# Hypernetwork pieces one attention round later, with reordered first products, last roundings, last score and adapter, on 8 cores

## The diff under test

First products: the first quarter is multiplied for tiles 0 and 1 together, `first_ups`, all that needs the first half of its weights before anything that needs the second half. For it GpSimd makes the first low part, and ScalarE rounds tile 1's activations before it rounds the second half of the weights. Roundings: the last quantised tile is rounded on VectorE. Rounds of attention: each hypernetwork piece comes one round later (piece 12 is left for stage C), the piece of round 6 goes into round 7, and the last score goes ahead of a transpose. The transpose of the natural rows moves from round 4 to round 2. `base_in` is loaded after the pieces, into another room, and the base of the adapter's weights is made in stage C. At the end of stage C and in the adapter some products, a transpose, a copy and the conditioning of tile 2 change places.

```diff
-HYPER_AT_B, HYPER_AT_C = {b: 4 + b for b in range(NB)}, {1: 13, 3: 14, 5: 15}
+HYPER_AT_B, HYPER_AT_C = {b: 3 + b for b in range(1, NB)}, {0: 12, 1: 13, 3: 14, 5: 15}
...
+        (wa_hi, wa_lo), (km1, q1, o0, o1, hy_more, nat), (base_in,) = shared(
             "up_pad",
             [(n, [P, QUARTERS, DC, 2 * QW], F32R) for n in ("wa_hi", "wa_lo")],
             [("km1", [P, 2, DC * BS, L], F32), ("q1", [P, DC * BS, 2, L], F32)]
-            + [(n, [P, DC, BT], F32) for n in ("o0", "o1")] + [("hy_more", [P, 2, 2, 512], F32), ("nat", [P, TILES, 2, D], F32)])
+            + [(n, [P, DC, BT], F32) for n in ("o0", "o1")] + [("hy_more", [P, 2, 2, 512], F32), ("nat", [P, TILES, 2, D], F32)],
+            [("base_in", [P, 4, D], F32)])
         (ones, ident_bf, absmax, q_step, q_inv, y_scale, part_max, abs_sum, w_scale, w_rec,
-          gelu, quant, q_t, wd_q, base_in, _, condw_in, _, prod_01, a_hi, a_lo), (_, wc_raw), (wc_hi, wc_lo) = shared(
+          gelu, quant, q_t, wd_q, _, condw_in, _, prod_01, a_hi, a_lo), (_, wc_raw), (wc_hi, wc_lo) = shared(
             "ffn_pad",
...
-                sp.dma_start(base_in[:, :, :], w_base).then_inc(base_ld, 16)
...
+                sp.wait_ge(score_done, NB)
+                sp.dma_start(base_in[:, :, :], w_base).then_inc(base_ld, 16)
...
+                pool.wait_ge(up_hi_made, 1)
+                pool.tensor_tensor(wa_lo[:, 0, 0], up_in(0, 0), wa_hi[:, 0, 0].bitcast(F32), ALU.subtract).then_inc(up_lo_first, 1)
                 split_a(1)
...
                 up_high(0, 0)
                 a_high(0)
+                a_high(1)
                 up_high(0, 1)
-                a_high(1)
...
                 hyper_out(3)
-                quants(3)
                 queries_out(0)
...
                     if b >= 1:
                         turned_out(b - 1)
+                    if b == 7:
+                        hyper_out(HYPER_AT_B[6])
                     exponent(b)
...
-                    hyper_out(HYPER_AT_B[b])
-                    if b == 4:
+                    if b not in (0, 6):
+                        hyper_out(HYPER_AT_B[b])
+                    if b == 2:
...
-                hyper_out(12)
+                hyper_out(11)
...
                 results_out(0)
-                results_out(1)
                 bias_up(2)
                 relu(2)
+                results_out(1)
...
                 a_scale(0)
-                split_up(0, 0)
+                a_scale(1)
                 dve.wait_ge(a_hi_made, 1)
                 dve.tensor_tensor(a_lo[:, 0], a_h[0], a_hi[:, 0].bitcast(F32), ALU.subtract).then_inc(a_lo_dve, 1)
-                a_scale(1)
                 split_up(0, 1)
...
                 quantise(3)
+                dve.wait_ge(round_done, TILES)
+                dve.wait_ge(q_turned, 2)
+                dve.tensor_scalar(quant[:, 1], prod[3], MAGIC, None, ALU.subtract).then_inc(quant_last, 1)
...
                         a_residual(3)
-                        dve.wait_ge(base_ld, 16)
-                        for i in range(2):
-
-                            step(dve.scalar_tensor_tensor(out=base[:, i], in0=base_in[:, 2 * i + 1], scalar=0.1,
-                                                          in1=base_in[:, 2 * i], op0=ALU.mult, op1=ALU.add))
-                        assert steps[0] == BASE_STEPS
...
+                    if m == 7:
+                        dve.wait_ge(base_ld, 16)
+                        for part in range(2):
+                            dve.scalar_tensor_tensor(out=base[:, part], in0=base_in[:, 2 * part + 1], scalar=0.1,
+                                                     in1=base_in[:, 2 * part], op0=ALU.mult, op1=ALU.add).then_inc(base_made, 1)
...
                 layer_norm(2)
+                d_condition(2)
+                layer_norm(3)
+                d_condition(3)
                 whole_weights(1, 1, 1)
-                layer_norm(3)
-                d_condition(2)
-                d_condition(3)
...
                         if t == 0 and q < 2:
-                            pe.wait_ge(up_lo_dve, DC * q + c + 1)
+                            pe.wait_ge(up_lo_dve, DC * q + c)
...
-                def first_up():
+                def first_ups():
 
                     hi, lo = ([w[:, 0, c] for c in range(DC)] for w in (wa_hi, wa_lo))
-                    pe.wait_ge(a_hi_made, 1)
                     pe.wait_ge(up_hi_made, 1)
-                    pe.matmul(a_u[0][:, :], a_hi[:, 0, 0], hi[0], start=True, stop=False)
-                    pe.wait_ge(up_lo_dve, 1)
-                    pe.matmul(a_u[0][:, :], a_hi[:, 0, 0], lo[0], start=False, stop=False)
+                    for t in range(2):
+                        pe.wait_ge(a_hi_made, t + 1)
+                        pe.matmul(a_u[t][:, :], a_hi[:, t, 0], hi[0], start=True, stop=False)
+                        pe.wait_ge(up_lo_first, 1)
+                        pe.matmul(a_u[t][:, :], a_hi[:, t, 0], lo[0], start=False, stop=False)
+                        pe.wait_ge((a_lo_dve, a_lo_pool)[t], 1)
+                        pe.matmul(a_u[t][:, :], a_lo[:, t, 0], hi[0], start=False, stop=False)
                     pe.wait_ge(up_hi_made, 2)
-                    pe.matmul(a_u[0][:, :], a_hi[:, 0, 1], hi[1], start=False, stop=False)
-                    pe.wait_ge(a_lo_dve, 1)
-                    for c in range(DC):
-                        pe.matmul(a_u[0][:, :], a_lo[:, 0, c], hi[c], start=False, stop=False)
-                    pe.wait_ge(up_lo_dve, DC)
-                    pe.matmul(a_u[0][:, :], a_hi[:, 0, 1], lo[1], start=False, stop=True).then_inc(a_up_done, 1)
+                    for t in range(2):
+                        pe.matmul(a_u[t][:, :], a_hi[:, t, 1], hi[1], start=False, stop=False)
+                        pe.matmul(a_u[t][:, :], a_lo[:, t, 1], hi[1], start=False, stop=False)
+                        pe.wait_ge(up_lo_dve, 1)
+                        pe.matmul(a_u[t][:, :], a_hi[:, t, 1], lo[1], start=False, stop=True).then_inc(a_up_done, 1)
 
                 def quants_turn(t):
-                    pe.wait_ge(quant_done, t + 1)
+                    if t < TILES - 1:
+                        pe.wait_ge(quant_done, t + 1)
+                    else:
+                        pe.wait_ge(quant_last, 1)
...
                 warm_up(1)
-                for q in range(QUARTERS):
+                first_ups()
+                for q in range(1, QUARTERS):
                     for t in range(2):
-                        if (t, q) == (0, 0):
-                            first_up()
-                        else:
-                            up(t, q)
+                        up(t, q)
                 conditions()
...
                 for b in range(NB):
+                    score(b)
                     if b == 7:
                         b_turn_back(0)
-                    score(b)
                     if b == 0:
                         values(0)
                         a_down(3)
                     if b >= 1:
                         turn_probs(b - 1)
+                    if b == 7:
+                        hyper(HYPER_AT_B[6])
                     if b == 2:
                         b_turn(1)
                     if b >= 2:
@@ -1461,15 +1475,15 @@
                         values(1)
                     if b == 6:
                         b_out(0)
-                    hyper(HYPER_AT_B[b])
+                    if b not in (0, 6):
+                        hyper(HYPER_AT_B[b])
                     if b == 2:
+                        natural_turn()
                         keys(1)
-                    if b == 4:
-                        natural_turn()
                 c_turn(0)
                 turn_probs(7)
                 attend(6)
-                hyper(12)
+                hyper(11)
                 attend(7)
...
-                for M in (last - 2, last - 1):
-                    c_down(M, 0)
+                c_down(last - 2, 0)
                 for M in (last - 6, last - 5, last - 4):
                     c_down(M, 1)
+                c_down(last - 1, 0)
                 c_down(last, 0)
                 for M in range(last - 3, last + 1):
                     c_down(M, 1)
@@ -1506,11 +1520,11 @@
                 d_down(1)
                 d_straight(0)
                 d_up(0)
+                d_turn(2)
                 d_straight(1)
-                d_up(1)
-                d_turn(2)
                 d_turn(3)
                 d_down(2)
+                d_up(1)
                 d_down(3)
                 d_straight(2)
                 d_up(2)
```

More of the change, by code:

```diff
@@ L55 @@
 C_NORM, C_AG, C_AB, C_AA, C_FG, C_FB, C_FA, C_LIN = range(8)
-CT_STEPS, BASE_STEPS = 5, 7
+CT_STEPS = 5
 SLOTS = 4
@@ L148, in build @@
             "ring_pad", [("ring", [P, SLOTS, PIECE], F32)], [("wd", [P, NB, D], F32), ("wu", [P, NB, D], F32)])
-        (wa_hi, wa_lo), (km1, q1, o0, o1, hy_more, nat) = shared(
+        (wa_hi, wa_lo), (km1, q1, o0, o1, hy_more, nat), (base_in,) = shared(
             "up_pad",
```

(12 more changed lines are left out.)

## What the kernel has to compute

```python
# x (64, 64, 256), cond (64, 64)
# A: gated feed-forward with quantised down projection
h = x * ((cond @ norm_w.T + 1)[:, None] * rsqrt(mean(x*x) + 1e-6))
val, gate = split(h @ up_w.T)                      # up_w (2048, 256)
h = val * gelu(gate)                               # (.., 1024)
x = round_to_127ths_of_row_max(h) @ ternary(down_w).T + x
# B: attention, 16 heads of 16, all 64 tokens of a sequence
h = (cond @ gamma_w.T) * rmsnorm(x) + cond @ beta_w.T
x = x + (cond @ alpha_w.T) * (softmax(q k^T / 4) v @ W_o.T)
# C: SwiGLU of 1024, again between conditioned norm and alpha
x = x + alpha * (silu(h @ gate_w.T) * (h @ hidden_w.T) @ out_w.T + out_b)
# layer norm with a conditioned bias
x = (layernorm(x) * weight + bias + tanh(cond @ lin_w.T + lin_b)) * weight + bias
# D: adapter whose weights a hypernetwork makes for each sequence
Wd_b = Wd + 0.1 * (cond @ Wdd.T + bdd).reshape(-1, 128, 256)   # Wdd (32768, 64)
Wu_b = Wu + 0.1 * (cond @ Wdu.T + bdu).reshape(-1, 256, 128)
x = x + relu(x @ Wd_b.T + bd) @ Wu_b.T + bu
```

## Baseline

| | |
|---|---|
| three runs | 144.4, 142.0, 141.71 us (median 142.0) |
| profiled execution, its own time | 143.15 us |
| span of its slowest core (core 3) | 141.4 us; the other cores 137.7 to 139.3 |
| mean granted TensorE clock of core 3 | 0.988 of full speed; other cores 0.998 to 1.000 |
| busy: PE, PEld, DVE, ACT, POOL | 131.2, 95.8, 84.1, 82.1, 51.7 us |
| chain that ended last | PE 61%, ACT 11%, DVE 11%, DMA 6%, issue 4%, POOL 3% |
| HBM read, written | 29.39 MB, 2.64 MB |

### One profiled run, no edit

One profiled execution on the slowest core, in us unless ns is written; L12 is line 12 of the kernel. 1 busy time (PEld: TensorE's weight loads), 2 busy tenths in 40 slices (PEclk: granted clock), 3 DMA queues, 4 the chain that ended last, 5 costly groups with the idle time before them and its releaser, 6 DMA issues.

```text
span 141.4 us, 3008 instructions; the slowest of 8 cores (137.7 to 141.4 us)
## 1 busy us (share of the span) xinstructions
PE 131.2 (93%) x1146; PEld 95.8 (68%) x1146; DVE 84.1 (59%) x182; ACT 82.1 (58%) x170; POOL 51.7 (37%) x75
## 2 busy tenths in 40 slices
PE   6948999999998989999999988999999999989982
PEld 2415776766855676557656645887979899979661
DVE  0055577869979235756239585781655439997730
ACT  4118666699348996986698467643334343244361
POOL 4005398400020000849547720134145458650600
PEclk9997799999999999999999999999999999999999
DMA  4899999995799999999999999996003691000012
GB/s 103 179 295 329 229 373 355 306 309 198 213 285 311 285 366 350 297 385 318 318 387 331 378 292 339 302 267 173 14 15 59 188 370 45 0 0 0 17 64 74
DMA packets 9263, 32.23 MB, mean 228 GB/s; under 512 B 1360, under 2 KB 4192, under 8 KB 6432
## 3 DMA queue, kind: packets, MB, share of 16 engines
q1 hardware_dynamic: 8928, 31.49, 70.7%
q10 hardware_dynamic: 320, 0.54, 1.6%
HBM read 29.39 MB, written 2.64 MB: 227 GB/s over the span
## 4 chain that ended last, share of the span: by engine, by line
PE 61%; ACT 11%; DVE 11%; DMA 6%; issue 4%; POOL 3%; ACTq 0%; DVEq 0%
PE bank_h L1167 7%; DMA ring<-w_up 6%; PE bank_pair L76 4%; PE bank_pair L78 3%; PE bank_pair L77 3%; PE bank_pair L1234 3%; PE bank_g L1282 3%; PE bank_o L76 3%; PE bank_p L1244 2%; PE bank_o L77 2%; ACT quant L554 2%; PE bank_o L78 2%; PE bank_u L76 2%; PE bank_p L78 2%; PE bank_p L76 2%
## 5 line engine op out<-in xcount | busy, mean ns | idle before, releaser
L493 POOL TENSOR_TENSOR act_lo<-act_f,act_hi 128x256 fp32r<-128x256 f32 x15 | 11.8, 791 | 24.0 <-ACT act_hi L719 24.0
L1167 PE MATMUL bank_h<-ring,small 128*32 128x512 f32 x128 | 16.9, 601 | 0.0
L485 POOL TENSOR_TENSOR wc_lo<-wc_raw,wc_hi 128x1024 fp32r<-128x1024 f32 x6 | 14.1, 2361 | 6.5 <-ACT wc_hi L572 4.4
L719 ACT ACTIVATE act_hi<-act_f 128x256 fp32r<-128x256 f32 x16 | 6.7, 418 | 11.5 <-DVE act_f L997 11.5
L407 POOL TENSOR_SCALAR mean_sq<-sumsq 128x2 f32<-128x2 f32 x6 | 1.2, 195 | 32.6 <-ACT xn L521 32.1
L929 DVE TENSOR_REDUCE s_max<-bank_pair 128x8 f32<-128x512 f32 x8 | 5.5, 690 | 9.3 <-PE bank_pair L1234 9.3
L76 PE MATMUL bank_pair<-h_hi,wc_hi 128*128 128x256 f32 x32 | 9.3, 292 | 0.8 <-issue 0.8
L76 PE MATMUL bank_p<-h_hi,wc_hi 128*128 128x256 f32 x32 | 9.1, 284 | 0.1
L77 PE MATMUL bank_pair<-h_lo,wc_hi 128*128 128x256 f32 x32 | 8.9, 278 | 0.0
L77 PE MATMUL bank_p<-h_lo,wc_hi 128*128 128x256 f32 x32 | 8.9, 277 | 0.0
L78 PE MATMUL bank_pair<-h_hi,wc_lo 128*128 128x256 f32 x32 | 8.9, 277 | 0.0
(11 more groups left out here) (229 smaller groups left out, 391.2 us busy)
## 6 DMA issues: line engine op xcount, KB each, us to landing
ring<-w_hyper SPq DMA_DIRECT2D x16, 1024.0 KB, 13.4
wc_raw<-w_ffn SPq DMA_DIRECT2D x3, 1024.0 KB, 12.5
ring<-w_up SPq DMA_DIRECT2D x3, 512.0 KB, 11.0
ring<-w_down SPq DMA_DIRECT2D x1, 1024.0 KB, 16.3
wb<-w_attn SPq DMA_DIRECT2D x1, 1024.0 KB, 18.9
adapter_weights<-hy_out SPq DMA_DIRECT2D x16, 64.0 KB, 9.4
adapter_weights<-hy_more SPq DMA_DIRECT2D x16, 64.0 KB, 6.0
nat<-natural_rows SPq DMA_DIRECT2D x2, 512.0 KB, 10.7
```

Source lines behind the costliest of these rows:

```text
L485: pool.tensor_tensor(wc_lo[:, i, cols], wc_raw[:, i, cols], wc_hi[:, i, cols].bitcast(F32), ALU.subtract).then_inc(ffn_lo_made, 1)
L493: pool.tensor_tensor(act_lo[:, m], act_f[:, m % 2], act_hi[:, m].bitcast(F32), ALU.subtract).then_inc(act_lo_made, 1)
L719: act.activation(act_hi[:, m], act_f[:, m % 2], ACT.Identity).then_inc(act_hi_made, 1)
L1167: ins = pe.matmul(bank_h[32 * j:32 * (j + 1), :], cond2[:, :], slot_of(HYPER_PIECE[k])[:, j * 512:(j + 1) * 512], start=True, stop=True)
```

## On the chip

Run time went down by 1.3%.

The changed kernel took 140.44 us (median of four, 139.74 to 140.51), the kernel before beside it 142.99 us (141.71 to 144.4); the ratio is 0.987, 95% interval 0.9835 to 0.9905. In a second comparison with more executions it was 0.9897 (0.9867 to 0.9927), and there the kernel before had a median of 141.38 us, so the first time of before, 142.0 us from three runs, was on the high side. The change is faster by 1.0 to 1.3%, about 1.5 us of 141.4.

The account below looks back on a forecast made before the run. TensorE was taken to bound the kernel, busy for 131.2 of 141.4 us. The terms 1.5 + 0.44 + 0.3 + 0.5 = 2.7 us took 142.0 to 139.3 us, range 137.8 to 141.2.

Parts of the forecast that it names:

- the first term: Start of the kernel: third product begins at about 13.6 instead of 15.14 us, worth 1.5 us.
- TensorE bounds the kernel: Whole kernel: TensorE is busy 131.2 of 141.4 us, so only its idle time or slow clock can be won.
- First products, 1.5 us: Start: tile 1's three products with the first half of the weights fill TensorE's 2.09 us idle gap, saving 1.5 us.
- Last rounding, 0.44 us: Before the first score: rounding leaves ScalarE's queue ahead of the queries, so the score's 0.44 us wait goes.
- Last round of attention, 0.3 us of 1.03 idle: Last attention round: the score and delayed pieces cover part of 1.03 us idle, counted as 0.3 us.
- End of stage C and adapter, 0.5 us of 0.87 idle: Two stretches at the kernel's end: 0.38 + 0.49 = 0.87 us idle, of which 0.5 us is counted.
- The pieces bring nothing by themselves: Attention rounds: moving pieces and base gains nothing itself, but gives loads room so the start's gain meets no wait.
- The way to be slower: Rounds to stage D: late pieces and adapter weights cost about 3 us beyond the start's gain, 143 to 145 us.

## Looking back

### Why the time was in the range and the first term was not

The forecast was 139.3 us, 137.8 to 141.2; the changed kernel took 140.44 us. The range reaches nearly to the 141.4 us of the unchanged kernel, so that to lie in it says little; the terms say more.

The measured gain of 1.0 to 1.3% has one main cause: the last rounding moved to VectorE and the new order of products at the end of stage C and in the adapter. Put into the kernel before alone, these took the span of a core, in the mean over all cores, from 138.62 to 137.66 us, where the full change reached 137.23, and gave a ratio of 0.9923. The new first products add 0.3 to 0.5 us in the mean of the cores; alone they moved the time by nothing that can be measured (ratio 1.000, 0.9953 to 1.0048).

- *TensorE bounds the kernel and only idle time or a slow clock can be won*: held. It was busy 93% of the span before and after, and the steps that became shorter are those in which its waits changed.
- *First products, 1.5 us, by the first half of the weights being multiplied for two tiles while the second half lands*: this is the step that failed. It was read from the slowest core of one execution, where the second half landed so late that TensorE stood still for 2.09 us and then ran 3.5 us at a granted clock of 0.52; from first to third product took 6.94 us. On the other seven cores of that same trace the second half came in time or up to 0.5 us late, and the step took 3.69 to 4.44 us. The median of the eight cores fell by 0.4 us only (3.80 to 3.37). In two profiled executions of the changed kernel the step took 2.9 to 3.0 us on eight of 16 cores, where the low parts were ready in time, against 3.7 us at best before. On the other eight it took 3.3 to 4.1 us, as the second matmul waited up to 0.5 us for the low part that GpSimd makes, or the third product up to 0.4 us for the one on VectorE. The change with the first products alone put back to their old order had cores 0.51 us later in the mean, and 0.35 us on the slowest. So the term was worth about 0.4 us in the mean of the cores, not 1.5, and on the slowest core it is not resolved: four earlier executions of the full change had a median of 138.65 us there, those with the old first products 138.35. Two of 53 further executions of the kernel before had such a low clock on a core (0.988 in its mean), as had one of eight of the change with the old first products and one of six with the new ones and the pieces in their old places, and none of nine of the full change; most times never held what the term priced.
- *Last rounding, 0.44 us, as the first score no longer waits for ScalarE*: held. From first keys to first score took 6.63 us before and 6.22 after, on every core.
- *Last round of attention, 0.3 us of 1.03 idle, filled by the last score and a delayed piece*: failed, 0. From first score to last SiLU took 74.5 us before and 74.6 after. The 0.45 us wait for a normalised tile went, but two pieces now stand in that round, and the second waits 0.49 us for ScalarE to copy the first out of the one bank they share. The Trainium skill, page "Perfetto Trace Analysis", section "Optimizing Tensor Performance", advises that independent matmul groups rotate through different PSUM banks so that the evacuation of one overlaps the next. The trace agrees: two groups on one bank, 0.49 us idle. That another bank would win it was not tried.
- *End of stage C and adapter, 0.5 us of 0.87 idle*: held, 0.42 from last SiLU to adapter, where a wait of 0.4 us for GpSimd went, and 0.15 in the adapter.
- *The pieces bring nothing by themselves but give their loads room, so that the gain of the start isn't lost to a wait for a piece*: held in the traces. With the early start and the pieces in their old places, two cores of eight waited 1.4 and 1.3 us for landings, and with the new start alone two of eight waited 0.5 and 0.3 us; with the pieces moved too, none of 16 cores in two executions did. The early start is not the only cause of such waits, for one of 24 cores with the old start and the old places waited 0.7 us. Moved without the early start they left the mean of the cores where it was (137.74 against 137.66). How much of the time they save with it stays open: 0.9922 (0.9873 to 0.9972) without them, 0.9897 (0.9867 to 0.9927) with them.
- *The way to be slower, late pieces that delay stage D*: did not come. The step from last SiLU to adapter became 0.4 us shorter, with the pieces late.

The sum as it should have been: 0.4 to 0.5 for the start, 0.4 for the rounding, 0 for the last round, 0.55 for the end, together 1.4 us. On the median of before in the larger comparisons, 141.38 us, this makes 140.0; the full change had 139.8 us there. The forecast of 139.3 us took off 1.3 us too much, from a time of before that was 0.6 us too high, and the two errors partly cancel: that is luck.

### What to carry to other kernels

Before pricing a wait of the slowest core, look for it on the other cores of the same execution: a wait that one of eight has may be a rare disturbance, and then a change that removes it is worth little in most executions. Compare stages from mark to mark on every core: gains of 0.4 us, which the kernel's time shows only over many executions, stand out there, as a step without loads repeats to 0.1 us. A piece of filler work fills one gap; two of them on one bank open a gap of the copy between them. And where the loads are at the limit (a DMA share of 0.99 in the last round before), an earlier start of the program needs a later use of what they bring.

### What the runs showed of the hardware

The start of a program differs between cores and executions of the same kernel by more than the change is worth: the first product began between 7.4 and 9.1 us over all profiled cores, depending on when the first loads had landed. On the core with the late landing, the granted clock fell to 0.52 in 12.5 to 16 us, 1.2 instead of 2.4 GHz, after TensorE had stood idle for 2.09 us up to 11.02 and 0.19 us up to 12.44; a matmul of 512 columns came every 0.43 us instead of 0.23. The other cores, with short waits, had 0.998 to 1.000 in the mean of the span.

The same subtraction of 128x512 takes 0.68 us on VectorE and 1.28 us on GpSimd, 1.9 times as long. The Trainium skill, page "GPSIMD Engine Reference", section 3.1, has 1.96 times for an addition of another size; the trace comes near it. In the changed kernel GpSimd makes the first low part, and where the first half of the weights lands late, as on core 3 (rounded from 7.74 on), the second matmul waits 0.50 us for it. VectorE is slower beside it, too: on core 3 its subtraction of 128x256 at 8.71 us took 1.30 us while GpSimd worked from 8.45 to 9.73. In the two profiled executions of the changed kernel it took 1.07 to 1.30 us on four cores on which the two overlapped by most of their length. Where GpSimd was idle it took 0.42 us, as in the kernel before:

```profile
8.21 0.42 DVE L862 TENSOR_TENSOR a_lo<-h,a_hi 128x256 fp32r<-128x256 f32 x1
```

What this slowing costs the kernel was not tried.

Single cores stood still for 0.5 us in the middle of a group of matmuls with no wait that the profile can name, here core 3 of the changed kernel at the attention output:

```profile
75.83 0.59 PE L1296 MATMUL bank_g<-o,wb 128*128 128x256 f32 x2 [0.54 <-issue]
```

It came on one core of the eight in this execution and, 0.53 us long and at another line, on one core of the kernel before with only the last rounding and the orders at the end changed; the step from first score to last SiLU took 75.4 us on both cores, instead of 74.5. Its cause was not looked into.
